# Four head pairs at a time in the values products and output projections of a fused attention and expert kernel

## The edit

The values products of four pairs are issued together in steps 1 and 5 of a batch, and their four projections in steps 2 and 6. The transposed probabilities get a second pair of buffers (in memory that is free until the expert stage), and the split results hold four pairs. ScalarE and VectorE split 400 columns at once instead of 200. The transposes wait in every step, instead of every second, for the copy of the previous ones.

```diff
+TOGETHER = 4
...
-        pT = sb("pT", [KT, 2, NKT, 2, LQ])
+        pT_a = sb("pT_a", [KT, 2, NKT, 2, LQ])
...
+        with ExitStack() as first:
+            pT_b = first.enter_context(nc.sbuf_tensor("pT_b", [KT, 2, NKT, 2, LQ], F32))
+            o_hi, o_lo = (first.enter_context(nc.sbuf_tensor(n, [128, TOGETHER, LQ], F32R)) for n in ("o_hi", "o_lo"))
+        pT = (pT_a, pT_b)
...
-                if u % 2 == 1 and past(n, 1) and steps_left(it, u, 2):
+                if u % TOGETHER == 1 and past(n, 1) and steps_left(it, u, 2):
 
                     pe.wait_ge(pT_ready, n - 1)
-                    if past(n, 3):
-                        pe.wait_ge(o_ready, groups_before(it, u, 3))
-                    if u % 4 == 3:
-
-                        half = u % PAIRS // 4 + 1
-                        pe.wait_ge(v_ready, VU * (it * 2 + u // PAIRS) + NKT * half)
-                    for i, lag in enumerate((3, 2)):
+                    if past(n, 5):
+                        pe.wait_ge(o_ready, groups_before(it, u, 5))
+                    pe.wait_ge(v_ready, VU * b + (NKT if g == 5 else 0))
+                    for i, lag in enumerate((5, 4, 3, 2)):
                         gv = (u - lag) % PAIRS
                         for j in range(NKT):
                             for h in range(2):
                                 cols = slice(gv * 128 + 64 * h, gv * 128 + 64 * h + 64)
-                                last = pe.matmul(ps_o[64 * h:64 * h + 64, i * LQ:(i + 1) * LQ], v_sb[:, j, cols], pT[:, i, j, h, :], start=j == 0, stop=j == NKT - 1)
+                                last = pe.matmul(ps_o[64 * h:64 * h + 64, i * LQ:(i + 1) * LQ], v_sb[:, j, cols], pT[i // 2][:, i % 2, j, h, :], start=j == 0, stop=j == NKT - 1)
                     last.then_inc(pv_ready, 1)
-                if u % 2 == 0 and past(n, 3) and steps_left(it, u, 3):
+                if u % TOGETHER == 2 and past(n, 5) and steps_left(it, u, 3):
...
-                    for j, lag in enumerate((4, 3)):
+                    for j, lag in enumerate((6, 5, 4, 3)):
...
-                    if u % 2 == 0 and past(n, 1):
+                    if past(n, 1):
                         pe.wait_ge(pT_ready, n - 1)
```

More of the change, by code:

```diff
@@ L137, in build @@
         q_raw = sb("q_raw", [128, AHEAD, LQ])
-        o_hi = sb("o_hi", [128, 2, LQ], F32R)
-        o_lo = sb("o_lo", [128, 2, LQ], F32R)
         v_sb = sb("v_sb", [KT, NKT, HD])
         probs = sb("probs", [LQ, 2, 2, LKA])
-        pT = sb("pT", [KT, 2, NKT, 2, LQ])
+        pT_a = sb("pT_a", [KT, 2, NKT, 2, LQ])
         zeros = sb("zeros", [128, XW])
@@ L322, in groups_before @@
         def groups_before(it, u, lag):
-            return it * (PER // 2) + (u - lag) // 2
+            return it * (PER // TOGETHER) + (u - lag) // TOGETHER
         def v_unit(b, g):
@@ L659, in step @@
                                 cols = slice(gv * 128 + 64 * h, gv * 128 + 64 * h + 64)
-                                last = pe.matmul(ps_o[64 * h:64 * h + 64, i * LQ:(i + 1) * LQ], v_sb[:, j, cols], pT[:, i, j, h, :], start=j == 0, stop=j == NKT - 1)
+                                last = pe.matmul(ps_o[64 * h:64 * h + 64, i * LQ:(i + 1) * LQ], v_sb[:, j, cols], pT[i // 2][:, i % 2, j, h, :], start=j == 0, stop=j == NKT - 1)
                     last.then_inc(pv_ready, 1)
-                if u % 2 == 0 and past(n, 3) and steps_left(it, u, 3):
+                if u % TOGETHER == 2 and past(n, 5) and steps_left(it, u, 3):
                     pe.wait_ge(o_ready, groups_before(it, u, 2))
-                    if static(it) and n == 4:
+                    if static(it) and n == 6:
                         pe.wait_ge(wp_ready, 2)
-                    elif u % PAIRS == 4:
-                        pe.wait_ge(x1_ready, it * 2 + (u - 4) // PAIRS)
-                    for j, lag in enumerate((4, 3)):
+                    elif g == 6:
+                        pe.wait_ge(x1_ready, b)
+                    for j, lag in enumerate((6, 5, 4, 3)):
                         go = (u - lag) % PAIRS
@@ L917, in step @@
                     last.then_inc(exp_done, 1)
-                if u % 2 == 1 and past(n, 1) and steps_left(it, u, 2):
+                if u % TOGETHER == 1 and past(n, 1) and steps_left(it, u, 2):
                     act.wait_ge(pv_ready, groups_before(it, u, 1))
-                    act.activation(o_hi[:].rearrange("p i q -> p (i q)"), ps_o[:, 0:2 * LQ], ACT.Copy).then_inc(o_hi_ready, 1)
+                    act.activation(o_hi[:].rearrange("p i q -> p (i q)"), ps_o[:, 0:TOGETHER * LQ], ACT.Copy).then_inc(o_hi_ready, 1)
                 vb, vi = v_unit(b, g)
@@ L1158, in step @@
                     dve.wait_ge(pT_in_psum, n)
-                    dve.tensor_copy(pT[:, 1 - buf, :, :, :].rearrange("p j h q -> p h j q"), ps_t[:KT, :, 0:NKT * LQ].rearrange("p h (j q) -> p h j q", j=NKT)).then_inc(pT_ready, 1)
-                if u % 2 == 1 and past(n, 1) and steps_left(it, u, 2):
+                    dve.tensor_copy(pT[(u - 1) % TOGETHER // 2][:, 1 - buf, :, :, :].rearrange("p j h q -> p h j q"), ps_t[:KT, :, 0:NKT * LQ].rearrange("p h (j q) -> p h j q", j=NKT)).then_inc(pT_ready, 1)
+                if u % TOGETHER == 1 and past(n, 1) and steps_left(it, u, 2):
                     dve.wait_ge(o_hi_ready, groups_before(it, u, 1))
-                    dve.tensor_tensor(o_lo[:].rearrange("p i q -> p (i q)"), ps_o[:, 0:2 * LQ], o_hi[:].bitcast(F32).rearrange("p i q -> p (i q)"), ALU.subtract).then_inc(o_ready, 1)
+                    dve.tensor_tensor(o_lo[:].rearrange("p i q -> p (i q)"), ps_o[:, 0:TOGETHER * LQ], o_hi[:].bitcast(F32).rearrange("p i q -> p (i q)"), ALU.subtract).then_inc(o_ready, 1)
                 if not (static(b) and b == 0):
```

## The computation

```python
q = (x @ Wq).reshape(b, lq, H, DK).transpose(0, 2, 1, 3)              # b=16, lq=100, H=16, DK=64
kv = (y @ Wkv).reshape(b, lkv, 2, H, DK).transpose(2, 0, 3, 1, 4)     # lkv=361
k, v = (kv[0], kv[1])
atten = jax.nn.softmax(jnp.einsum('bhid,bhjd->bhij', q, k) * SCALE, axis=-1)
res = jnp.einsum('bhij,bhjd->bhid', atten, v)
res = res.transpose(0, 2, 1, 3).reshape(b, lq, H * DK)
out = res @ Wproj + bproj
...
x = x + _L0_xattn_ref(_layernorm(x, axis=-1), ctx_768, ...)
x = x + _L0_ffn_ref(_layernorm(x, axis=-1), ...)
```

## Where the time went without the edit

| | |
|---|---|
| median of three runs (lowest to highest) | 847.25 us (845.0 to 848.21) |
| profiled execution, its time / span in the profile | 845.19 us / 843.4 us |
| TensorE matmuls busy | 807.7 us, 96% |
| VectorE / ScalarE / GpSimd busy | 57% / 50% / 53% |
| TensorE matmuls busy from 100 to 500 us | 400 of 400 us |
| mean granted TensorE clock | 0.981 |
| chain that ended last, share on TensorE | 85% |

### Profiler output for the unedited kernel

How to read it: one execution, slowest core, us unless ns; L and a number is a source line. 1 busy time by engine, 2 the same in 40 slices (tenths; PEclk the granted TensorE clock), 3 DMA queues, 4 the chain that set the end, 5 groups by cost and what they waited for, 6 DMA issues and landing times.

```text
span 843.4 us, 17884 instructions
## 1 busy us (share of the span) xinstructions
PE 807.7 (96%) x6366; PEld 683.5 (81%) x6367; DVE 477.8 (57%) x1022; ACT 421.9 (50%) x1172; POOL 445.1 (53%) x533
## 2 busy tenths in 40 slices
PE   7699999999999999999999999999799998999994
PEld 6588888888888888888888888888689987788873
DVE  3585656656555655655555565666756543555552
ACT  4554555555555545545455455555534232456551
POOL 1467556565655656555665655664400531466663
PEclk8999999999999999999999999999889999899998
DMA  8820000000000000000000000000043222922111
GB/s 283 261 65 19 2 19 2 18 0 18 18 0 18 0 18 16 2 18 0 18 0 18 18 0 0 2 2 2 1 192 146 70 68 91 377 35 36 32 17 17
DMA packets 18521, 40.39 MB, mean 48 GB/s; under 512 B 2380, under 2 KB 13908, under 8 KB 17460
## 3 DMA queue, kind: packets, MB, share of 16 engines
q1 hardware_dynamic: 14946, 36.03, 12.7%
q0 software_dynamic: 3184, 3.30, 2.4%
q10 hardware_dynamic: 354, 0.58, 0.3%
HBM read 32.06 MB, written 8.16 MB: 48 GB/s over the span
## 4 chain that ended last, share of the span: by engine, by line
PE 85%; DVE 7%; ACT 4%; DMA 2%; issue 1%; POOL 1%; SPq 0%; DVEq 0%; POOLq 0%; ACTq 0%
PE ps L577 10%; PE ps L682 10%; PE ps L564 10%; PE ps L660 8%; PE ps L644 7%; PE ps L831 7%; PE ps L556 6%; PE ps L672 6%; PE ps L746 5%; PE ps L781 4%; PE ps L842 4%; PE ps L583 4%; ACT probs L916 1%; DVE nmax L1143 1%; PE ps L569 1%
## 5 line engine op out<-in xcount | busy, mean ns | idle before, releaser
L480 POOL TENSOR_TENSOR probs<-probs,rinv 100x722 f32<-100x722 f32 x128 | 178.0, 1391 | 140.1 <-DVE rinv L1148 140.1
L1143 DVE TENSOR_REDUCE nmax<-ps 100x2 f32<-100x722 f32 x128 | 116.1, 907 | 123.2 <-PE ps L644 123.1
L916 ACT ACTIVATE probs<-ps,nmax 100x361 f32<-100x361 f32 x256 | 142.1, 563 | 60.5 <-DVE nmax L1143 60.5
L885 ACT ACTIVATE v_sb<-ps 121x512 f32<-121x512 f32 x96 | 57.2, 597 | 181.2 <-PE ps L583 181.2
L682 PE MATMUL ps<-ident,probs 100*121 100x100 f32 x768 | 106.7, 275 | 1.0 <-POOL probs L480 0.9
L682 PEld LDWEIGHTS ps<-ident,probs 100*121 100x121 f32 x768 | 92.3, 186 | 9.5 <-POOL probs L480 1.6
L1159 DVE COPY pT<-ps 121x600 f32<-121x600 f32 x128 | 98.0, 766 | 0.9 <-PE ps L682 0.9
L465 POOL TENSOR_TENSOR q_hi<-q_raw,one 128x100 fp32r<-128x100 f32 x128 | 46.0, 360 | 98.4 <-ACT q_raw L880 98.2
L556 PEld LDWEIGHTS ps<-xnT,wq_sb 128*128 128x128 f32 x512 | 74.7, 192 | 18.4 <-DVE kT_lo L1115 8.7
L556 PE MATMUL ps<-xnT,wq_sb 128*128 (+1 forms) x512 | 77.8, 275 | 7.3 <-DVE kT_lo L1115 6.5
L528 POOL TENSOR_TENSOR w_up_lo<-w_ex,w_up_hi 128x1408 fp32r<-128x1408 f32 x16 | 53.1, 3321 | 55.9 <-DMA out<-x_sb 27.1
(11 more groups left out here) (173 smaller groups left out, 1938.8 us busy)
## 6 DMA issues: line engine op xcount, KB each, us to landing
w_ex<-experts SPq DMA_DIRECT2D x7, 2176.0 KB, 12.9
y_raw<-ylay SPq DMA_DIRECT2D x15, 364.0 KB, 3.1
xs_dram<-zeros SPq DMA_DIRECT2D x1, 2838.0 KB, 18.5
w_sh<-experts SPq DMA_DIRECT2D x1, 2176.0 KB, 8.6
xs<-xs_dram SPq DMA_DIRECT2D x16, 129.0 KB, 2.2
out<-x_sb SPq DMA_DIRECT2D x4, 400.0 KB
x_sb<-x SPq DMA_DIRECT2D x3, 400.0 KB
w_sh<-wkv SPq DMA_DIRECT2D x2, 512.0 KB, 8.3
```

The source lines that it names most:

```text
L480: pool.tensor_tensor(probs[:, buf, :, 0:LKV], probs[:, buf, :, 0:LKV], rinv[:, buf, :].unsqueeze(2).broadcast_to([LQ, 2, LKV]), ALU.mult). ...
L916: last = act.activation(probs[:, buf, h, 0:LKV], ps_s[:LQ, h, 0:LKV], ACT.Exp, bias=nmax[:, buf, h:h + 1], scale=1.0, accum_out=rsum[:, bu ...
L1143: dve.tensor_reduce(nmax[:, buf, :], ps_s[:LQ, :, 0:LKV], AX.X, ALU.max, negate=True).then_inc(nmax_ready, 1)
```

## A guess before measuring

The prediction took TensorE to bound the attention loop. Waits for probabilities of 18 us over 16 batches, less 5 us of saved exits, gave 13 us slower, shaded a little to 859 us, with 849 to 866 us 8 times in 10.

## On the chip

The kernel now needs 2.5% more time.

The changed kernel takes 868.28 us, the median of four runs (866.93 to 868.73), against 847.07 us (845.0 to 848.21) for the kernel before in the same comparison. The ratio is 1.0251, with a 95% interval of 1.0228 to 1.0274. The change costs 21 us.

The account below looks back on a forecast made before the run.

Parts of the forecast that it names:

- Its direction: Whole kernel: slower by over 0.5%, chance 0.78; within 0.5% 0.12; faster by over 0.5% 0.10.
- The saved exits: TensorE leaving the values products: about 32 exits dropped at 0.125 us, plus unhidden first loads, giving 4 to 6 us.
- such a load: First weight load after each exit from the values products: not hidden, estimated at 0.05 us.
- The wait for the probabilities: Transposes wait for GpSimd's scaled probabilities: about 0.95 us in a batch's last step, 0.15 to 0.2 us in the middle.
- 1.1 to 1.2 us in each of 16 batches, 18 us, less 5 us: Attention loop: both waits for probabilities over 16 batches, less the saved exits, make the kernel 13 us slower, shaded a little.
- TensorE bounds the loop: Attention loop: TensorE shows no idle stretch; transposes, values products and projections of the groups run back to back.

Follow-up runs that it names:

- the kernel before with the filler: Kernel before, plus 12 useless products ahead of the transposes in the first step of every batch but the first; 863.14 us, ratio 1.0189.

## Looking back

### Why the prediction was wrong

The prediction said 859 us, with 849 to 866; measured were 868. Its direction held, and so did the kind of mechanism: TensorE, which had been busy throughout, now waits for other engines. But it forecast 12 us of loss and there were 21, and it had only one of three chains that TensorE waits for.

**The main cause.** TensorE takes its work in order, and four of a batch's eight attention steps now have nothing between the scores and the transposes, two in the middle and two at the turn to the next batch. TensorE is then faster round the step than the other engines' chains that start from it, and waits for them. In a steady batch the waits are 1.37 us, found by comparing the time from one pair's transposes to the next pair's:

- 0.20 us in the fifth step: 3.97 us, against 3.77 us when GpSimd scales only half of the probabilities.
- 0.87 us at the turn, from the transposes of pair 6, in a batch's last step, to those of pair 7, in the next batch's first: 4.01 us, against 3.14 us in a kernel where only the projections are moved and the values products stay two by two.
- 0.30 us in the step after that, ahead of the router's products: 5.66 us, against 4.23 us before plus the 1.13 us that the doubled products add in the middle of the batch, where nothing waits (5.99 less 4.86).

Three kinds of evidence meet. The weight loads ahead of transposes, products, projections, query projection and router stood 81.2 us instead of 62.8, and the waits that grew end on GpSimd's probabilities, VectorE's low part of the keys and ScalarE's copy of x. The same useless work put into the first step of a batch cost 16.3 us in the kernel before and 5.2 us in the changed one. And halving the scaling and the maximum shortened the changed kernel's batch by 0.37 us and the old kernel's by nothing. What the change moved had not been overhead. It had covered latency.

**The saved exits.** The prediction took 4 to 6 us for leaving the narrow products 32 times less. Taking the steps without their waits, a batch lost 0.79 and 0.77 us where projections went, twice 1.18 us where products went, and gained 0.70, 0.71 and twice 1.13 us: 0.25 us less in sum, 4 us for 16 batches. The term is right, at the low end of its range. One reason shows in the trace: transposes behind projections load their first weights under the last projection (load at 317.27, matmul at 317.38), those behind scores or products do not (both at 313.47), and two sets a batch lost that cover, about 0.1 us each. The prediction had 0.05 us for such a load, and only as a saving. The trace has an idle gap of 0.25 us wherever the 64-row scores give way to other tiles, in both kernels, and of about 0.12 us behind the values products.

The Trainium skill, "TensorEngine Tiling (Array Packing)", section Key Properties, states that changing the tiling mode drains the engine. The trace agrees: the gaps of 0.25 and 0.12 us stand where 64-row or 64-column tiles give way to full ones.

**The wait for the probabilities.** The prediction put the transposes of the last pair at 0.95 us of waiting and those of the middle at 0.15 to 0.2 us. Measured are 0.87 and 0.20 us. The second is what it was said to be. The first agrees in size, but it was not what held the turn of the batch. With the scaling halved the interval fell from 4.01 to 3.67 us, and the next rose from 5.66 to 5.99 us: nothing was won over the two. Two other chains are as long together. TensorE stands about 0.53 us in the last step for VectorE's low part of the keys (3.67 less 3.14 us; 3.50 with the maximum halved too), and about 0.63 us ahead of the router's products (5.99 less 5.36 us) for ScalarE's copy of x, or 0.30 us where the wait for the probabilities comes first. 0.53 and 0.63 us are 1.16 us, and 0.87 and 0.30 us are 1.17 us. So the agreement of 0.95 with 0.87 us is in part luck: shortening the one chain that the prediction had would have given back only the 0.20 us of the middle.

**The step that failed** is the sum "1.1 to 1.2 us in each of 16 batches, 18 us, less 5 us". It counted one chain at the turn of the batch, and it took the ends of the attention to cost what a steady batch costs. A steady batch lost 1.10 us (1.37 of waits less 0.25 of saved exits), which is 17.6 us for 16 of them, where the sum had 13. The ends lost 5.7 us beyond that (23.3 us lie between the two profiled executions), where it had nothing.

- ScalarE's copy of x was left out, 0.30 us a batch beyond the wait for the probabilities and about 5 us in all. It starts behind the copies of the projected keys, so it too follows TensorE by a fixed time. In the kernel before it ended just ahead of the router's products, which had 0.79 us of projections before them. With the projections put together and the values products left two by two, this wait was about 0.63 of the 0.72 us that a batch lost, and the kernel took 860.03 us.
- The first batch is 46.28 us long instead of 42.12, which is 3.1 us beyond the 1.10 of a steady batch. TensorE was granted less clock there in the profiled execution, as the rows below show.
- The end: the interval into the last batch is 8.06 instead of 4.80 us, where doubled products account for 1.1 us, a longer wait for the low part of the keys for 0.6 (1.04 us instead of 0.40), and the rest falls where the granted clock was low (0.74 from 594 to 600 us); the last batch itself is 1.3 us shorter, and from the last transposes to the end of the kernel it takes 236.0 instead of 233.3 us, as four pairs' products and projections are left over and not two.

Together: 13 x 1.10 = 14.3 us in the steady batches, 4.2 in the first, 3.3 and less 1.3 in the last two, 2.7 behind the attention make 23.2 of the 23.3 us between the two spans (843.4 and 866.7 us). The medians differ by 21.2 us, as the profiled execution of the kernel before was one of its faster ones.

TensorE's use in the middle stretches of the two kernels (before first): length of the stretch, matmul busy time and count, load busy time and count, then VectorE, ScalarE and GpSimd, the clock, DMA share and GB/s.

```profile
100.00:200.00 100.00, 100.00 (x895) 84.66 (x894) 57.31 (x121) 52.07 (x167) 59.87 (x83) 1.00 0.05 12
```

```profile
100.00:200.00 100.00, 97.76 (x858) 82.06 (x857) 56.50 (x112) 51.86 (x163) 59.35 (x82) 1.00 0.04 12
```

These are rows of the kernel before, at the turn of a batch: ScalarE's copy of the keys, the transposes and the router's products.

```profile
316.21 0.47 ACT L877 ACTIVATE kT_hi<-ps 128x362 fp32r<-128x362 f32 x1 [1.29 <-PE ps L569]
...
317.38 0.78 PE L682 MATMUL ps<-ident,probs 100*121 100x100 f32 x6
...
318.00 0.44 PE L628 MATMUL ps<-router_sb,hT 128*100 128x7 f32 x4
```

Matmuls busy for 100 of 100 us had been read as "TensorE bounds the loop". That was true, and it did not say by how much. In the first step of a batch the probabilities were ready 1.0 us ahead of the transposes (316.36 and 317.38 us). The copy of x had an estimated 0.14 us: in the kernel with only the projections moved, where it bound, the router's products began 1.65 us after ScalarE started to copy the keys (323.91 to 325.56 us), and in the kernel before they began 1.79 us after it (316.21 to 318.00 us).

The Trainium skill, "Perfetto Trace Analysis", section Identifying the Most-Contended Engine, says that busy matmuls are a poor measure of how near TensorE is to its limit, and load time a better one. The trace agrees in that loads filled 84.7% of the stretch while the matmuls showed 100%.

### What to carry to other kernels

Before work is moved out of a step of an in-order engine, list every chain that leaves that engine and comes back to it, and compare each with the work that would be left between the two points; the shortest margin decides, and when one chain is shortened the next takes over. Here steps of nearly equal length had covered the latency, and alternating long and short ones left the short ones bare. To tell idle time from a real cost, put useless work of known price into the suspected gap, and into the same place of the kernel before as a control.

### What the runs showed of the hardware

In the first batch of the changed kernel, where steps 3 and 4 have neither products nor projections, the stretch from 40 to 50 us had a clock of 0.66; in the kernel before it was 1.00. These are TensorE's rows of that stretch, of before and of after: busy time and count, clock, DMA share, GB/s.

```profile
40.00:50.00 10.00, 8.71 (x77) 1.00 0.74 197
```

```profile
40.00:50.00 10.00, 8.61 (x42) 0.66 0.73 198
```

The engine shows busy in both, but with 42 instructions instead of 77; TensorE had stood 2.30 us for the low part of the keys up to 34.7 us in the kernel before and 34.9 us in the changed one. From 35 to 40 us it did 26 matmuls in the changed kernel and 50 in the one before, at a clock of 1.00 in both; from 40 to 45 us the clock was 0.57 and 1.00. A low count alone does not tell: from 25 to 35 us both kernels did only 39 to 42 matmuls, at 1.00, and the kernel before did 29 from 40 to 45 us, also at 1.00. The two levels are 2.4 and 1.2 GHz, and these are their averages. 10 us at 0.66 is 3.4 us of lost clock, which is about the 3.1 us that the first batch lost beyond the steady ones. All four profiled kernels with the whole change in them showed 0.57 to 0.70 in the stretch from 40 to 45 us. Of the four others three showed 1.00, and the fourth, the kernel before with the filler, 0.72 after a low stretch that had begun at 25 us. Of the eight kernels only the one before was at 0.99 or more throughout from 20 to 50 us: with half the scaling and maximum it had 0.68 from 30 to 35 us, and with the projections alone moved the clock was 0.50 in the same stretch. So low stretches in the first batch are not peculiar to the change; what brings them was only read from one profile of each kernel and not tested by a run, and stays open. At the end of the attention the changed kernel had 0.74 from 594 to 600 us, the kernel before 1.00 from 577 to 600 us.

A routed tile more is dear. The time from the last transposes of the attention to the end of the profile was 236.0 us in the changed kernel, 242.5 us with one load of rows more (half the scaling) and 249.6 us with two more (half the maximum too); in the kernel before it was 233.3 us, and 248.5 us with two more. That is 6.5 to 7.6 us for each.
